# Q rows made four quads ahead, sums added a turn later, three sets of block operands

### What is the reference?

```python
# layer 0, per edge, then summed by destination
msg_in = concat([h[src], h[dst], edge_attr], axis=-1)
msgs = maximum(msg_in @ mW1 + mb1, 0) @ mW2 + mb2
agg = segment_sum(msgs, dst, N) / clip(count, 1)[:, None]
# layers 1 to 3 also gather by src and sum by dst
aggr = segment_sum(h[src] (* weight), dst, N)
```

### Which lines change?

Q rows have six buffers instead of four and two places in each of two PSUM banks instead of one. The first four quads' Q rows are made before the loop; in the loop TensorE makes those of quad q+4 behind `seg(q)`. VectorE's turn q begins with the addition of quad q-1 and the copy of the Q rows of quad q+3, where it ended with the addition of quad q and the copy for q+2. `seg` has one more wait, for a Q copy. The operands of the blocks have three sets instead of two and are built two turns ahead of their use instead of one. Messages (`R`) and one-hot matrices (`oh`) move into the space of `g3`, which is not yet in use.

```diff
@@ -148,21 +148,23 @@
             assert at[0] <= RING * UC * 32 * NT // 2
             return room[:, at[0] - words:at[0]]
 
-        GS, QS, TS, RS, OS, OUTS = 6, 4, 4, 3, 3, 4
-        mov_w = carve(2 * NW * KCOLS)
-        movw_w = carve(2 * PARTS * NW * KCOLS)
-        sta_w = carve(2 * NW * 128)
+        GS, QS, TS, RS, OS, OUTS, SETS = 6, 6, 4, 3, 3, 4, 3
+        LEAD = 4
+        mov_w = carve(SETS * NW * KCOLS)
+        movw_w = carve(SETS * PARTS * NW * KCOLS)
+        sta_w = carve(SETS * NW * 128)
         cnt_w = carve(OUTS * 32 * NT // 2)
         wout_w = carve(OUTS * 32 * NT)
         G = carve(GS * 4 * D).rearrange("p (k c d) -> p k c d", k=GS, c=4)
         Qr = carve(QS * D).rearrange("p (k d) -> p k d", k=QS)
         sT = carve(TS * QE).rearrange("p (k e) -> p k e", k=TS)
         row_bc = carve(TS * QE // 2).bitcast(bf16).rearrange("p (k e) -> p k e", k=TS)
-        R = carve(RS * 4 * D).rearrange("p (k c d) -> p k c d", k=RS, c=4)
-        oh = carve(OS * QE).rearrange("p (k c n) -> p k c n", k=OS, c=4)
-        mov = mov_w.bitcast(bf16).rearrange("p (s i c t) -> p s i c t", s=2, i=NW, t=2)
-        movw = movw_w.bitcast(bf16).rearrange("p (s a i c t) -> p s a i c t", s=2, a=PARTS, i=NW, t=2)
-        sta = sta_w.bitcast(bf16).rearrange("p (s i n t) -> p s i n t", s=2, i=NW, t=2)
+        g3_flat = g3[:, :, :].rearrange("p t d -> p (t d)")
+        R = g3_flat[:, 0:RS * 4 * D].rearrange("p (k c d) -> p k c d", k=RS, c=4)
+        oh = g3_flat[:, RS * 4 * D:RS * 4 * D + OS * QE].rearrange("p (k c n) -> p k c n", k=OS, c=4)
+        mov = mov_w.bitcast(bf16).rearrange("p (s i c t) -> p s i c t", s=SETS, i=NW, t=2)
+        movw = movw_w.bitcast(bf16).rearrange("p (s a i c t) -> p s a i c t", s=SETS, a=PARTS, i=NW, t=2)
+        sta = sta_w.bitcast(bf16).rearrange("p (s i n t) -> p s i n t", s=SETS, i=NW, t=2)
         cnt_out = cnt_w.bitcast(bf16).rearrange("p (s h c) -> p s h c", s=OUTS, h=NT)
         w_out = wout_w.rearrange("p (s h c) -> p s h c", s=OUTS, h=NT)
         ring = [room[:, k * UC * 16 * NT:(k + 1) * UC * 16 * NT] for k in range(RING)]
@@ -225,6 +227,10 @@
 
         def bank(j, n=512):
             return ps[:, 512 * j:512 * j + n]
+
+        def q_bank(n):
+            at = 128 + 128 * (n // 2 % 2)
+            return bank(2 + n % 2)[:, at:at + 128]
 
         def dense_bank(j):
             return j if j else 7
@@ -961,8 +967,8 @@
             dve.memset(ST[:, :], 0.0).then_inc(s_zero, 1)
 
             def add(q):
-                if q + 2 < NQ:
-                    dve.wait_ge(s_Qmm, q + 3)
+                if q + LEAD < NQ:
+                    dve.wait_ge(s_Qmm, q + LEAD + 1)
                 else:
                     dve.wait_ge(s_seg, q + 1)
                 if q == 0:
@@ -974,10 +980,10 @@
                     .then_inc(s_add, 1)
 
             def q_window(n):
-                dve.wait_ge(s_Qmm, n + 1)
+                dve.wait_ge(s_Qmm, max(n + 1, LEAD))
                 if n >= QS:
                     dve.wait_ge(s_pre, n - QS + 1)
-                dve.tensor_copy(Qr[0:WIN, n % QS, :], bank(2 + n % 2)[0:WIN, 128:256]).then_inc(s_Qr, 1)
+                dve.tensor_copy(Qr[0:WIN, n % QS, :], q_bank(n)[0:WIN, :]).then_inc(s_Qr, 1)
 
             def onehot(q):
                 if q >= OS:
@@ -998,9 +1004,9 @@
                     .to_broadcast([128, NW, n, 2])
 
             def block_operands(u):
-                if u >= 2:
-                    dve.wait_ge(s_wmm, 2 * (u - 1))
-                k = u % 2
+                if u >= SETS:
+                    dve.wait_ge(s_wmm, 2 * (u - SETS + 1))
+                k = u % SETS
                 link(dve.tensor_tensor(mov[:, k, :, :, :],
                                        iota_k[:, :, :].rearrange("p (a c) t -> p a c t", a=1)
                                        .to_broadcast([128, NW, KCOLS, 2]), blocks_of(Kt, u, KCOLS), ALU.is_equal))
@@ -1076,9 +1082,13 @@
             onehot(0)
             window_rows(0)
             window_rows(1)
-            q_window(0)
-            q_window(1)
+            for n in range(LEAD):
+                q_window(n)
             for q in range(NQ):
+                if q >= 1:
+                    add(q - 1)
+                    if q - 1 + LEAD < NQ:
+                        q_window(q - 1 + LEAD)
                 if q + 1 < NQ:
                     onehot(q + 1)
                 if q + 2 < NQ:
@@ -1094,11 +1104,9 @@
                     bias_h0(0)
                 if q == 80:
                     bias_x(B_BE)
-                if 0 <= q + 1 - LAG < STEPS:
-                    block_operands(q + 1 - LAG)
-                add(q)
-                if q + 2 < NQ:
-                    q_window(q + 2)
+                if 0 <= q + 2 - LAG < STEPS:
+                    block_operands(q + 2 - LAG)
+            add(NQ - 1)
 
             def factors_begin(r):
                 dve.wait_ge(s_degT, r + 1)
@@ -1320,8 +1328,7 @@
 
             def q_window(n):
                 at = first(n)
-                pe.matmul(bank(2 + n % 2)[:, 128:256], hT[:, at:at + 128], w_m1[:, 1, :], start=True, stop=True)\
-                    .then_inc(s_Qmm, 1)
+                pe.matmul(q_bank(n), hT[:, at:at + 128], w_m1[:, 1, :], start=True, stop=True).then_inc(s_Qmm, 1)
 
             def pre(n):
                 if n == 0:
@@ -1343,6 +1350,7 @@
                 pe.wait_ge(s_oh, n + 1)
                 if n >= 2:
                     pe.wait_ge(s_add, n - 1)
+                pe.wait_ge(s_Qr, min(max(n - 1, 0) + LEAD, NQ))
                 for c in range(4):
                     last = pe.matmul(bank(2 + n % 2, 128), R[:, n % RS, c, :], oh[:, n % OS, c, :],
                                      start=c == 0, stop=c == 3)
@@ -1397,8 +1405,8 @@
                 if u >= 0:
                     blocks(u, 0)
                 seg(q)
-                if q + 2 < NQ:
-                    q_window(q + 2)
+                if q + LEAD < NQ:
+                    q_window(q + LEAD)
                 if u >= 0:
                     blocks(u, 1)
```

### What did one profiled run look like?

One profiled execution on the slowest core, in us unless ns is written; L12 is line 12 of the kernel. 1 busy time (PEld: TensorE's weight loads), 2 busy tenths in 40 slices (PEclk: granted clock), 3 DMA queues, 4 the chain that ended last, 5 costly groups with the idle time before them and its releaser, 6 DMA issues.

```text
span 1088.2 us, 21175 instructions
## 1 busy us (share of the span) xinstructions
PE 924.6 (85%) x8131; PEld 767.6 (71%) x8131; DVE 618.4 (57%) x1791; ACT 361.5 (33%) x794; POOL 501.9 (46%) x476
## 2 busy tenths in 40 slices
PE   2337898989898887889888888499997999999997
PEld 1337897979888877889888866245566888884444
DVE  6347988888888885799888757911014011132111
ACT  2403444444444443345444445600112001128100
POOL 3277777777777777777877710610000000012000
PEclk9868999999999998999899999699998999999999
DMA  6733766666666677867576667036164877685621
GB/s 165 195 90 87 200 179 195 181 200 181 188 180 189 186 187 155 295 187 209 173 195 194 186 208 279 1 121 231 41 238 161 325 257 297 232 301 182 211 90 33
DMA packets 115933, 201.52 MB, mean 185 GB/s; under 512 B 17108, under 2 KB 81751, under 8 KB 115572
## 3 DMA queue, kind: packets, MB, share of 16 engines
q1 hardware_dynamic: 96196, 169.16, 46.7%
q0 software_dynamic: 13872, 28.32, 11.6%
q10 hardware_dynamic: 5760, 2.62, 1.0%
HBM read 131.37 MB, written 68.69 MB: 184 GB/s over the span
## 4 chain that ended last, share of the span: by engine, by line
PE 53%; POOL 20%; DVE 8%; issue 7%; DMA 6%; ACT 5%; SPq 1%; ACTq 0%; DVEq 0%; POOLq 0%
POOL room L559 19%; PE ps L1472 16%; PE ps L1468 13%; PE ps L1337 5%; PE ps L1338 4%; PE ps L1367 4%; PE ps L1347 4%; DMA room<-p_rows,idx 3%; PE ps L1452 2%; ACT h L670 1%; PE ps L1365 1%; DMA room<-dst_row 1%; DVE bn L872 1%; ACT h L799 1%; ACT hT L803 1%
## 5 line engine op out<-in xcount | busy, mean ns | idle before, releaser
L559 POOL DMA_INDIRECT room<-p_rows,idx x416 | 445.9, 1072 | 126.8 <-issue 123.4
L1337 PE MATMUL ps<-room,ident 128*128 128x128 f32 x832 | 177.7, 297 | 99.5 <-DVE room L980 58.7
L1337 PEld LDWEIGHTS ps<-room,ident 128*128 128x128 f32 x832 | 133.4, 202 | 113.1 <-issue 69.7
L1472 PE MATMUL ps<-room,pair 128*128 128x512 bf16 (+1 forms) x1050 | 206.6, 358 | 0.6 <-POOL pair L586 0.5
L1472 PEld LDWEIGHTS ps<-room,pair 128*128 128x128 bf16 x1050 | 96.8, 98 | 106.4 <-POOL pair L586 2.0
L1367 PE MATMUL ps<-room 128*128 128x100 bf16 x2400 | 170.6, 208 | 0.0
L1338 PE MATMUL ps<-room 128*128 128x128 f32 x832 | 168.4, 286 | 0.0
L1011 DVE TENSOR_TENSOR room<-room,Wp 128x800 bf16<-128x800 bf16 x300 | 155.5, 572 | 0.0
L1365 PE MATMUL ps<-room 128*128 128x100 bf16 x800 | 152.5, 210 | 0.0
L1367 PEld LDWEIGHTS ps<-room 128*128 128x128 bf16 x2400 | 149.0, 98 | 2.5
L700 ACT ACTIVATE room<-ps 128x512 f32<-128x512 f32 x104 | 62.1, 597 | 249.8 <-PE ps L1338 249.8
(11 more groups left out here) (175 smaller groups left out, 911.5 us busy)
## 6 DMA issues: line engine op xcount, KB each, us to landing
weight_blocks<-room SPq DMA_DIRECT2D x100, 400.0 KB
room<-count_blocks SPq DMA_DIRECT2D x12, 3200.0 KB, 11.5
room<-weight_blocks SPq DMA_DIRECT2D x12, 3200.0 KB, 10.8
count_blocks<-room SPq DMA_DIRECT2D x100, 200.0 KB
room<-dst_row SPq DMA_DIRECT2D x104, 128.0 KB
room<-p_rows,idx POOLq DMA_INDIRECT x416
edge_windows<-room SPq DMA_DIRECT2D x1, 3328.0 KB
pair<-degrees SPq DMA_DIRECT2D x2, 1600.0 KB
```

Source lines behind the costliest of these rows:

```text
L559: return pool.indirect_dma_start(to, None, table, bass.IndirectOffsetOnAxis(ap=at, axis=0))
L1337: pe.matmul(to, ident[:, :], G[:, n % GS, c, :], start=True, stop=False)
L1472: last = pe.matmul(bank(dense_bank(j), 32 * c), Hp[:, t, a, :], ring_c[k][:, 0:c, t, :], start=a == 0 and t == 0, stop=a == PARTS - 1 and ...
```

### How fast was the old version?

| what | before |
|---|---|
| time, median of three | 1090.58 us |
| time of the profiled execution | 1090.02 us |
| its span in the trace | 1088.2 us |
| TensorE busy (matmul) | 924.6 us, 85% |
| VectorE busy | 618.4 us, 57% |
| ScalarE busy | 361.5 us, 33% |
| GpSimd busy | 501.9 us, 46% |
| gathers of P rows (L559), 416 | 445.9 us busy, 1072 ns each, 126.8 us idle before them |
| chain that ended last, by engine | PE 53%, POOL 20%, DVE 8%, issue 7%, DMA 6%, ACT 5% |

### What was predicted before the run?

The prediction took GpSimd's back-to-back gathers to bound the loop; 0 to 3.4 us saved inside it, nothing behind it, and unchanged gather stretching with a few us of play gave 1089.5 us, range 1083.5 to 1094.5.

### What happened to the run time?

Slower: a run takes 0.56% more time than it did.

The changed kernel took 1096.11 us (median of 11 runs, 1091.45 to 1100.11) against 1090.15 us (median of 11 runs, 1086.30 to 1091.51) of the kernel before: a ratio of 1.0056, 95% interval 1.0040 to 1.0073. It is slower by about 6 us. The profiled execution took 1095.77 us.

The account below looks back on a forecast made before the run.

Parts of the forecast that it names:

- GpSimd sets the loop: Loop over 104 quads: GpSimd's 416 gathers run one behind the other, nearly all idle between them 0.3 us of issue.
- the "about 54" of the prediction: GpSimd in the loop: the time in us from which its 416 gathers were said to run, until 630 us.
- most of both waits would go: Loop: TensorE's 58.7 us for the Q copy and VectorE's 88.2 us for the Q matmul mostly become waiting for gathered rows.
- the loop's tail would stay: Loop's end: last gather, 4.46 us until it lands, some 7 us of TensorE until ScalarE reads at 641.85 us; order unchanged.
- the same sum of stretching: Gathers beside VectorE in the loop, 0.94 us when quiet, 3.10 us beside a long addition: same total, a few us either way.
- The slower way that the prediction named: VectorE's more regular turns meet gathers more often: 0.03 us more on each of 416 gives 1103 us; slower by over 0.2%: 0.18.

### Why was the prediction wrong?

The prediction held that GpSimd's gathers set the loop, that the waits which the change removes are not on that path, and that the time would stay, at 1089.5 us (1083.5 to 1094.5). It took 1096.11 us.

The main cause: with TensorE's wait for the Q copy gone, VectorE's turns fall into another rhythm against the gathers, its operations hold the gathers up for longer, and the gathers set the length of the loop. The gathers grew from 445.9 to 452.1 us in all, and the rows of the last one landed at 640.83 us instead of 635.03 us, 5.8 us later, as much as the span grew. With that one wait put back into the changed kernel, and nothing else undone, the gathers took 446.7 us and the kernel 1088.15 us, 0.9989 of the time before (0.9970 to 1.0008). The traces show where the holding grew: the compare that makes VectorE's first block operand, right behind its window rows (the matrix that spreads Q rows over the edges), held 19 gathers for 8.9 us in all before the change and 41 for 23.4 us after it; with the wait put back it was 16 for 6.6 us. Other holds shrank, those of the three products with the weights that follow from 22.0 to 13.7 us.

Point by point:

- That GpSimd sets the loop was right. With VectorE's block operands left out of the changed kernel, the gathers shrank by 38.4 us in all and the span of the profiled execution by 38.8 us, although TensorE, ScalarE and SyncE did the same work. The gathers of P rows run from 59.5 to 631.9 us in the kernel before; the "about 54" of the prediction falls among seven gathers of another table, which stand under the same line.
- That most of both waits would go, TensorE's for the Q copy and VectorE's for the Q matmul, and turn into waiting for gathered rows, was right for TensorE alone: its waits for the Q copy fell from 58.7 to 27.1 us, those for gathers that had not landed rose from 36.1 to 72.8 us. VectorE's waits before its additions stayed, 88.2 and 86.6 us, but in 56 waits instead of 94: the waits of some 0.35 us in its fast turns went, and those that are left are longer on average.
- That the loop's tail would stay was right on balance: the last gather landed 0.9 us sooner after its start, which is why its start 6.7 us later made 5.8 us, and 1.6 us of lower clock in the last quad were given back in the dense layers.
- The step that failed: "VectorE does the same work in the loop, so I expect the same sum of stretching". The work is the same (618.4 and 617.0 us), the sum is not. Over 0.94 us, 416 gathers had 445.9 - 391.0 = 54.9 us before and 452.1 - 391.0 = 61.1 us after. How long a gather is held depends on where in VectorE's turn it starts, and that place depends on the waits.
- The slower way that the prediction named, VectorE's turns meeting the gathers more often, was right in its direction, at half its size: 0.015 us a gather, where it put 0.03 us and 1103 us. But the turns do not meet the gathers more often: 178 gathers took over 1.00 us before and 170 after, and those 170 were held for longer.

The Trainium skill, "SBUF — State Buffer", section "Who interferes with whom", says that VectorE in its 2-port modes and GpSimd take turns on a port pair, and that the loser waits for the whole of the other's operation. The trace agrees that a gather waits for VectorE's operations as wholes: in the kernel after, one that started beside an addition of 3.48 us took 3.42 us, not 0.94 us, and ended 0.81 us after the addition. That addition is a `tensor_tensor` with two inputs in SBUF, for which the same section of the Trainium skill knows no 2-port mode: it says that such an operation contends with GpSimd instructions that read SBUF, and infers that it does not stall the writing of a DMA's descriptors. Here one did hold up a gather that GpSimd issued, and the measurement decides; whether it held a read or the writing of descriptors, no run here shows.

What stays open: why, without the wait, the gathers come to start more often beside the window rows and that compare. It is not the length of the turn alone, since two more copies of the Q rows in each of VectorE's turns brought turns of 4.7 us back without bringing the time back (1093.99 us, 1082 ns a gather).

### What carries over to other kernels?

Before a wait is removed, look at what the engine that sets the end does in that stretch, and whether it shares something with the engine that is set free: here the freed waits were worth nothing, and the shift that came with them cost 6 us. Where one engine issues gathers back to back, sum their lengths over the shortest one: in the kernel before these are 55 us, all that there was to win from them, and leaving out part of VectorE's work beside them showed 32 us of it at once (445.9 to 413.7 us).

### What did the runs show of the hardware?

A gather that VectorE holds up ends a constant time after the operation that held it: 164 of the 170 gathers over 1.00 us in the kernel after, and 162 of 178 before, ended 0.80 to 0.83 us after one of VectorE's operations. In the kernel after, GpSimd's gather and then VectorE's addition beside it (instructions in order of time, 462 to 470 us):

```profile
464.63 3.42 POOL L565 DMA_INDIRECT room<-p_rows,idx  x1 [0.30 <-issue]
```

```profile
463.76 3.48 DVE L1074 TENSOR_TENSOR h<-h,bc 128x3200 f32<-128x3200 f32 x1
```

The addition ends at 467.24 us, the gather at 468.05 us, 0.81 us later. In the kernel before, a gather of 3.10 us ended at 470.50 us, 0.82 us after the end of the same addition (466.20 + 3.48 = 469.68 us); and in the kernel after, a gather of 1.76 us ended at 260.19 us, 0.82 us after a compare that ended at 259.37 us. An undisturbed gather takes 0.94 us, so by estimate it is held about 0.12 us after its start (0.94 - 0.82).

Not all operations hold it. In the kernel after, this gather started inside a reduction and took its usual time (instructions in order of time, 128 to 132 us, GpSimd's and then VectorE's):

```profile
130.03 0.94 POOL L565 DMA_INDIRECT room<-p_rows,idx  x1 [0.30 <-issue]
```

```profile
129.64 1.09 DVE L1057 TENSOR_REDUCE degw<-pair 128x7 f32<-128x896 f32 x1
```
